# First attention of a fused model: scores in 32-row tiles, row sums from columns of ones, normalisation between two block transposes

### What does this kernel compute?

```python
q = (x @ Wq + bq).reshape(B, S, H, Dh).transpose(0, 2, 1, 3)   # S = 96, H = 12, Dh = 16
k = (x @ Wk + bk).reshape(B, S, H, Dh).transpose(0, 2, 1, 3)
v = (x @ Wv + bv).reshape(B, S, H, Dh).transpose(0, 2, 1, 3)
scores = jnp.einsum('bhqd,bhkd->bhqk', q, k) / SCALE
attn = jax.nn.softmax(scores, axis=-1)
out = jnp.einsum('bhqk,bhkd->bhqd', attn, v)
out = out.transpose(0, 2, 1, 3).reshape(B, S, D)
return out @ Wo + bo
...
h = h + _L0_attn_ref(_layernorm(h, axis=-1), ...)
```

### Which lines change?

The queries and keys stay in groups of 32 rows, two heads of 16 rows each. ScalarE writes the keys twice with a mask, once for the even and once for the odd head of each group, and a score matmul takes one group of 32 rows and both copies: six matmuls of 192 columns, in three row tiles, for four matmuls over 96 rows. The heads are taken in another order (`head_at`), and the host lays out the output weights to suit. The value tiles have columns of ones behind the 16 value columns, so that the values product also gives the row sums. VectorE transposes its result in blocks of 32x32, takes the reciprocal of the sums, multiplies into a packed tile without most of the padding, and transposes back. The separate row sum, the widening on GpSimd, its transposes on TensorE and their copy on ScalarE go, and the output product has two chunks. VectorE's program is written out in full instead of as a loop.

```diff
+TB = T // HPAD
+
+
+def head_at(r, s):
+
+    return HH * (s // 2) + 2 * r + s % 2
+
+
...
-        qk = sb("qk", [HALF, 2, 4, T])
-        kb = sb("kb", [HALF, 2, 2, HH, T])
+        qT = sb("qT", [HALF, 2, 2, T])
+        kT = sb("kT", [HALF, 2, 2, 2, T])
         vv = sb("vv", [T, 4, NH, HPAD])
         p = sb("p", [T, 2, NH, T])
         pT = sb("pT", [T, NG, HG, T])
-        oT = sb("oT", [128, NG, T])
-        rw = sb("rw", [T, 2, NH, HPAD])
-        rT = sb("rT", [128, NG, T])
-        ones = sb("ones", [T, NH])
+        oT = sb("oT", [128, 2, T])
+        turned = sb("turned", [128, NG, TB, HPAD])
+        recip = sb("recip", [128, NG, TB])
+        packed = sb("packed", [128, TB, HG, DH])
...
-            pool.memset(ones[:, :], 1.0).then_inc(s_ones, 1)
-            pool.memset(vv[:, :, :, :], 0.0).then_inc(s_vset, 1)
-            pool.wait_ge(s_ones, 1)
+            pool.memset(vv[:, :, :, :], 1.0).then_inc(s_vset, 1)
+            pool.wait_ge(s_vset, 1)
             pool.memset(xT[HALF:HALF + 1, :, 1, :], 1.0).then_inc(s_set, 1)
...
-            def block_diagonal(b, i):
-                item(pool, s_qks, b)
-                reused(pool, s_sc, b, 2)
-                k = i % 2
-                for hf in range(2):
-                    ins = pool.tensor_tensor(
-                        kb[:, k, hf, :, :], qk[:, k, 2 + hf, :].unsqueeze(1).broadcast_to([HALF, HH, T]),
-                        hmask[:, :].unsqueeze(2).broadcast_to([HALF, HH, T]), ALU.mult)
-                ins.then_inc(s_kb, 1)
-
-            def widen(b, i):
-
-                item(pool, s_rs, b)
-                reused(pool, s_rTp, b, 2)
-                k = i % 2
-                pool.tensor_tensor(rw[:, k, :, :], rs[:, k, :].unsqueeze(2).broadcast_to([T, NH, HPAD]),
-                                   ones[:, :].unsqueeze(2).broadcast_to([T, NH, HPAD]), ALU.mult).then_inc(s_rw, 1)
-
-            steps(pool, B, [(add_bias, 0), (widen, 3), (block_diagonal, 1)])
+            steps(pool, B, [(add_bias, 0)])
 
...
-                reused(act, s_kb, b, 2)
-                act.activation(qk[:, i % 2, :, :], bank_qk, ACT.Copy).then_inc(s_qks, 1)
+                act.activation(qT[:, i % 2, :, :], bank_qk[:, 0:2, :], ACT.Copy)
+                for par in range(2):
+                    ins = act.activation(kT[:, i % 2, :, par, :], bank_qk[:, 2:4, :], ACT.Copy, scale=hmask[:, par:par + 1])
+                ins.then_inc(s_qks, 1)
 
...
-            def r_copy(b, i):
-                item(act, s_rTp, b)
-                reused(act, s_oTs, b, 1)
-                act.activation(rT[:, :, :], bank_rT, ACT.Copy).then_inc(s_rTs, 1)
-
-            steps(act, B, [(exponent, 3), (qk_copy, 1), (v_copy, 1), (p_copy_first, 3), (x_copy, 0), (p_copy_last, 3),
-                           (r_copy, 3)])
+            steps(act, B, [(exponent, 3), (qk_copy, 1), (v_copy, 1), (p_copy_first, 3), (x_copy, 0),
+                           (p_copy_last, 3)])
...
-            def row_sum(b, i):
-                item(v, s_exp, b)
-                v.tensor_reduce(sm[:, i % 2, :], p[:, i % 2, :, :], AX.X, ALU.add).then_inc(s_sum, 1)
-                item(v, s_sum, b)
-                v.reciprocal(rs[:, i % 2, :], sm[:, i % 2, :]).then_inc(s_rs, 1)
-
             def divide(b, i):
                 item(v, s_oTp, b)
-                item(v, s_rTs, b)
                 reused(v, s_op, b, 1)
-                v.tensor_tensor(oT[:, :, :], bank_oT, rT[:, :, :], ALU.mult).then_inc(s_oTs, 1)
-
+                v.transpose(turned[:, :, :, :].rearrange("p r n lane -> p (r n lane)"),
+                            bank_oT.rearrange("p r t -> p (r t)")).then_inc(s_sum, 1)
+                v.wait_ge(s_sum, 3 * b + 1)
+                v.reciprocal(recip[:, :, :], turned[:, :, :, DH]).then_inc(s_sum, 1)
+                v.wait_ge(s_sum, 3 * b + 2)
+                v.tensor_tensor(packed[:, :, 0:NG, :], turned[:, :, :, 0:DH].rearrange("p r n d -> p n r d"),
+                                recip[:, :, :].rearrange("p r n -> p n r").unsqueeze(3).broadcast_to([128, TB, NG, DH]),
+                                ALU.mult).then_inc(s_sum, 1)
+                v.wait_ge(s_sum, 3 * b + 3)
+                v.transpose(oT[:, :, :].rearrange("p c (n lane) -> p n c lane", lane=HPAD),
+                            packed[:, :, :, :].rearrange("p n (c r) d -> p n c (r d)", c=2)).then_inc(s_oTs, 1)
+
+            v.memset(packed[:, :, NG, :], 0.0)
...
-            steps(v, B, [(divide, 4), (row_sum, 3), (residual, 5), (norm_input, 0), (maximum, 2), (subtract, 2)])
+            few_steps(B, [(divide, 4), (residual, 5), (norm_input, 0), (maximum, 2), (subtract, 2)], UNROLL)
...
             def score(b, i):
-                item(pe, s_kb, b)
+                item(pe, s_qks, b)
                 reused(pe, s_sub, b, 1)
-                k = i % 2
-                q = [qk[:, k, hf, :] for hf in range(2)]
-                for hf, h0, n, r, c in ((0, 0, 4, 0, 0), (0, 4, 2, 1, 0), (1, 0, 2, 1, 2), (1, 2, 4, 2, 0)):
-                    mm = pe.matmul(g.ps[0:T, 3 + r, c * T:(c + n) * T], q[hf],
-                                   kb[:, k, hf, h0:h0 + n, :].rearrange("p h t -> p (h t)"), start=True, stop=True)
+                for hf in range(2):
+                    for r in range(NG):
+                        rows = slice(HPAD * r, HPAD * r + HPAD)
+                        mm = pe.matmul(g.ps[0:T, 3 + r, 2 * hf * T:2 * (hf + 1) * T], qT[rows, i % 2, hf, :],
+                                       kT[rows, i % 2, hf, :, :].rearrange("p a t -> p (a t)"), start=True, stop=True,
+                                       tile_position=(HPAD * r, 0))
...
-                    mm = pe.matmul(bank_oT[HPAD * j:HPAD * (j + 1), r, :], vv[:, i, r * HG + j, :], pT[:, r, j, :],
+                    mm = pe.matmul(bank_oT[HPAD * j:HPAD * (j + 1), r, :], vv[:, i, head_at(r, j), :], pT[:, r, j, :],
...
-                reused(pe, s_rTs, b, 1)
...
-                pe.wait_ge(s_rw, b + 1)
-                for r in range(NG):
-                    mm = pe.transpose(bank_rT[:, r, :], rw[:, i % 2, r * HG:(r + 1) * HG, :].rearrange("p h w -> p (h w)"),
-                                      g.ident[0:T, 0:T])
-                mm.then_inc(s_rTp, 1)
...
-                for r in range(NG):
-                    mm = pe.matmul(bank_out, oT[:, r, :], wo[:, r, :], start=(r == 0), stop=(r == NG - 1))
+                for c in range(2):
+                    mm = pe.matmul(bank_out, oT[:, c, :], wo[:, c, :], start=(c == 0), stop=(c == 1))
...
-        "head_mask": np.kron(np.eye(HH), np.ones((DH, 1))).astype(np.float32),
+        "head_mask": np.kron(np.ones((HH // 2, 1)), np.kron(np.eye(2), np.ones((DH, 1)))).astype(np.float32),
...
-    wo = np.zeros((NH, HPAD, D), np.float32)
-    wo[:, :DH] = a["L0_attn_Wo"].reshape(NH, DH, D)
-    q["a0_wo"] = wo.reshape(NH * HPAD, D)
+    wo = np.zeros((2, HG, 2, DH, D), np.float32)
+    heads = a["L0_attn_Wo"].reshape(NH, DH, D)
+    for r in range(NG):
+        for s in range(HG):
+            wo[r // 2, s, r % 2] = heads[head_at(r, s)]
+    q["a0_wo"] = wo.reshape(2 * 128, D)
```

More of the change, by code:

```diff
@@ L177, in build @@
                     g.a0 = dict(wqk=weight("wqk", [HALF + 1, 2, 2 * D]), wv=weight("wv", [HALF + 1, 2, D]),
-                                wo=weight("wo", [128, NG, D]), bo=weight("bo", [T, D]), hmask=weight("hmask", [HALF, HH]),
+                                wo=weight("wo", [128, 2, D]), bo=weight("bo", [T, D]), hmask=weight("hmask", [HALF, 2]),
                                 sl=weight("sl", [NS, D]), sl_scale=weight("sl_scale", [NS, 1]))
@@ L266, in load_attention0 @@
     sp.dma_start(w["wv"][HALF:HALF + 1, 1, :], A["a0_wv"][D:D + 1, :]).then_inc(g.s_w0, 16)
-    sp.dma_start(w["wo"][:, :, :], A["a0_wo"].rearrange("(r p) n -> p r n", r=NG)).then_inc(g.s_w0, 16)
+    sp.dma_start(w["wo"][:, :, :], A["a0_wo"].rearrange("(c p) n -> p c n", c=2)).then_inc(g.s_w0, 16)
     sp.dma_start(w["bo"][:, :], A["a0_bo"].unsqueeze(0).broadcast_to([T, D])).then_inc(g.s_w0, 16)
@@ L418, in attention0 @@
         mx = sb("mx", [T, 2, NH])
-        sm = sb("sm", [T, 2, NH])
-        rs = sb("rs", [T, 2, NH])
         s_w, s_slw = g.s_w0, g.s_slw
[L423 to L428, removed]
+        s_set, s_vset = sem("set"), sem("vset")
+        s_xn, s_bo, s_xTp, s_xTs, s_qkp, s_vp, s_qks, s_vs = (
+            sem(n) for n in ("xn", "bo", "xTp", "xTs", "qkp", "vp", "qks", "vs"))
+        s_sc, s_mx, s_sub, s_exp, s_sum = (sem(n) for n in ("sc", "mx", "sub", "exp", "sum"))
+        s_pTp, s_pTs, s_oTp, s_oTs, s_op, s_res, s_st, s_ln = (
+            sem(n) for n in ("pTp", "pTs", "oTp", "oTs", "op", "res", "st", "ln"))
         s_sl, s_slroot, s_slT = (sem(n) for n in ("sl", "slroot", "slT"))
@@ L437, in attention0 @@
         bank_pT = [g.ps[0:T, 6 + r % 2, 0:HG * T] for r in range(NG)]
-        bank_rT = g.ps[:, 7, 0:NG * T].rearrange("p (r t) -> p r t", t=T)
         block = ctx.enter_context(nc.Block())
@@ L485, in _ @@
```

(1 more changed line is left out.)

### What does the profiler show before the change?

How to read it: one execution, slowest core, us unless ns; L and a number is a source line. 1 busy time by engine, 2 the same in 40 slices (tenths; PEclk the granted TensorE clock), 3 DMA queues, 4 the chain that set the end, 5 groups by cost and what they waited for, 6 DMA issues and landing times. The chain is left out here.

```text
span 1105.9 us, 23004 instructions
## 1 busy us (share of the span) xinstructions
PE 854.4 (77%) x7560; PEld 704.6 (64%) x7561; DVE 603.4 (55%) x1401; ACT 432.1 (39%) x1022; POOL 398.7 (36%) x390
## 2 busy tenths in 40 slices
PE   3599999999977980444445599889157999999994
PEld 2477887878667960222223467667156999999994
DVE  1657777777753610111111668887794656555552
ACT  5245555545554320000001047764442444444442
POOL 1345444454301300000000026674275565555552
PEclk9689999999955575666668789999557999999998
DMA  9490000000000039989994190000432333332331
GB/s 286 133 409 1 1 0 0 0 0 0 1 1 2 2 113 364 368 361 355 338 336 114 32 399 2 0 0 1 132 79 61 51 50 51 52 50 49 53 53 19
DMA packets 38126, 119.42 MB, mean 108 GB/s; under 512 B 7538, under 2 KB 28564, under 8 KB 33716
## 3 DMA queue, kind: packets, MB, share of 16 engines
q1 hardware_dynamic: 25108, 104.40, 25.6%
q0 software_dynamic: 10848, 12.67, 7.1%
q10 hardware_dynamic: 2112, 1.57, 1.0%
HBM read 105.87 MB, written 11.14 MB: 106 GB/s over the span
## 5 line engine op out<-in xcount | busy, mean ns | idle before, releaser
L1029 PE MATMUL psum<-flat,m_yT 64*32 64x384 f32 x624 | 48.0, 671 | 104.3 <-issue 103.0
L1646 POOL DMA_INDIRECT out_h<-x_ys,idx x55 | 87.3, 1587 | 98.9 <-ACT x_ys L1671 79.3
L1770 PE MATMUL psum<-w_pairs,x_h_hi 128*128 x330 | 101.7, 370 | 1.1 <-DVE x_h_lo L1698 1.1
L1029 PEld LDWEIGHTS psum<-flat,m_yT 64*32 64x32 f32 x624 | 17.7, 143 | 130.0 <-issue 130.0
L986 DVE COPY f_hid<-psum 128x384 f32<-128x384 f32 x16 | 8.9, 558 | 148.7 <-PE psum L1029 148.7
L1222 POOL MEMSET b_ones<- 96x96 f32 x1 | 0.2, 178 | 242.8 <-POOLq L122 242.8
L1772 PE MATMUL psum<-w_pairs,x_h_lo 128*128 x330 | 82.8, 251 | 0.0
L1698 DVE TENSOR_TENSOR x_h_lo<-psum,x_h_hi 128x384 fp32r<-128x384 f32 x110 | 56.3, 553 | 38.8 <-ACT x_h_hi L1667 36.8
L464 POOL TENSOR_TENSOR a_kb<-a_qk,a_hmask 96x576 f32<-96x576 f32 x64 | 72.2, 1147 | 6.2 <-ACT a_qk L497 6.2
L622 PE MATMUL psum<-a_kb,a_qk 96*96 96x384 f32 (+1 forms) x256 | 67.7, 407 | 0.0
L550 DVE TENSOR_REDUCE a_mx<-psum 96x12 f32<-96x1152 f32 x32 | 43.3, 1354 | 41.8 <-PE psum L622 41.8
(11 more groups left out here) (274 smaller groups left out, 2460.2 us busy)
## 6 DMA issues: line engine op xcount, KB each, us to landing
flat<-in_slot_w SPq DMA_DIRECT2D x27, 2304.0 KB, 21.7
ring_last<-in_slot_w SPq DMA_DIRECT2D x5, 2304.0 KB, 27.9
flat<-in_moe_w SPq DMA_DIRECT2D x1, 10752.0 KB, 29.7
flat<-in_x_patches SPq DMA_DIRECT2D x4, 1536.0 KB, 14.6
out_h<-flat SPq DMA_DIRECT2D x1, 2304.0 KB, 12.2
xtab<-flat SPq DMA_DIRECT2D x4, 576.0 KB, 4.0
m_y<-in_fc_b SPq DMA_DIRECT2D x1, 1536.0 KB, 18.4
m_y<-f_y2g ACTq DMA_DIRECT2D x16, 96.0 KB
```

What stands on the lines that cost most here:

```text
L1029: mm = pe.matmul(b_h[n][r][B * c:B * (c + 1), :], g.yT[rows, k, SC * gr + c, :], w1[c // 2][rows, c % 2, k, n * N2:(n + 1) * N2], start=(k ...
L1646: pool.indirect_dma_start(out=A["out"][:, :], out_offset=bass.IndirectOffsetOnAxis(ap=g.idx[:, i:i + 1], axis=0), in_=ys[:, i % 2, :], in_ ...
L1770: pe.matmul(b_y[u % 2], h_hi[:, k, :], g.w_pairs[:, :, k, bass.ds(e, 1), :].rearrange("p two a d -> p two (a d)"), start=(k == 0), stop=False)
```

### What were the times without the change?

| | |
|---|---|
| timed, median of three runs | 1104.42 us |
| profiled execution, its own time | 1107.96 us |
| its span | 1105.9 us |
| busy over the span: TensorE, VectorE, ScalarE, GpSimd | 854.4, 603.4, 432.1, 398.7 us |
| window 200 to 300 us, inside the first attention: TensorE, VectorE, ScalarE, GpSimd busy | 98.89, 74.45, 51.83, 45.96 us |
| granted clock of TensorE in that window | 1.00 |
| granted clock of TensorE, 320 to 330 us, in the stage behind | 0.50 |

### What was predicted before the run?

TensorE was taken to bound the first attention: 7.70 us per sample falls to about 6.0 by its list, taken as 6.2 with VectorE as tight; 32 times 1.5 us saves 48 us, giving 1057 us, range 1044 to 1084.

### Did it help?

The kernel now needs 3.5% less time.

The changed kernel takes 1066.49 us (median, 1064.07 to 1077.18) against 1104.58 us in the same comparison: ratio 0.965, 95% interval 0.962 to 0.968, 38.1 us less. The spans of the profiled executions are 1063.7 and 1105.9 us, 42.2 us apart. The timed runs of the changed kernel spread over 13 us; the one of 1077.18 us had a mean granted clock of 0.817, the other three 0.829 to 0.831, and as it left no trace it stays open where it lost the clock.

The account below looks back on a forecast made before the run.

Parts of the forecast that it names:

- TensorE bounds the stage: First attention: TensorE is busy throughout in its steady part at clock 1.00, 7.70 us per sample, 32 samples about 246 us.
- Scores 1.3 us shorter: Scores on TensorE: three tiles of 32 rows run side by side, 0.8 us in place of 2.11 us per sample.
- Output product 0.33 us shorter: Output product on TensorE: two chunks instead of three save a third of its 1.22 us, about 0.33 us.
- The turns of the row sums are worth 0.1 us only: Three transposes on TensorE go, saving 0.1 us, as the third values product waits for ScalarE's copy in any case.
- VectorE becomes as tight as TensorE, 5.9 to 6.1 us: VectorE in the first attention: new normalisation takes 1.8 us, its sample 5.9 to 6.1 us with waits, as tight as TensorE.
- 6.2 us per sample, 48 us in all: First attention: a sample takes 6.2 us, saving 1.5 us for each of 32 samples, 48 us.
- Without overlap still 15 us faster: Score tiles on TensorE: if the row tiles do not overlap, only some 15 us are gained.
- The slower case, a clock of 0.50 from shorter bursts with gaps: TensorE, first attention: granted clock falls to 0.50, a sample takes about 11.5 us, the kernel about 1225 us; slower chance 0.05.

### Why was the prediction right, and where its steps were off?

The main cause of the gain: three score tiles, each on its own 32 rows of TensorE, run at the same time, and TensorE's list of work sets the time of the stage. The scores take 0.83 us per sample in place of 1.94, which is 1.11 of the 1.35 us by which a sample shrank (7.70 to 6.35). With the same six products all on one group of rows, the scores filled 2.19 us of TensorE instead of 0.90, and a sample took 7.63 us at full clock, only 0.07 less than before the change. That kernel took 1137.5 us, 30 us more than before the change, as TensorE also lost clock.

- **TensorE bounds the stage.** Right, before and after. After the change its only gap with a named releaser is 0.27 us per sample, and 0.62 us more work on VectorE left the sample at 6.35 us. The Trainium skill, TensorE: Matmul & The Clock Gate, section "Part 3: Packing small matmuls — row/col tiling", reports 3.07 times for four row tiles of 32 rows and 512 columns. The trace agrees in kind: for three tiles of 192 columns, the same instructions took 2.12 us from their start to the next block on one row group and 0.83 us on three, 2.6 times less.
- **Scores 1.3 us shorter.** Right in mechanism, oversized: 1.11 us. The prediction subtracted its 0.8 us for the tiles from the busy time of the old scores, 2.11 us, of which the end overlaps the next block; start to start it was 1.94 us before and 0.83 after.
- **Output product 0.33 us shorter.** Right: 0.32 us.
- **The turns of the row sums are worth 0.1 us only.** Right: 0.06 us, as TensorE waits for ScalarE's copy in that place. Three turns that nobody reads, put back there, cost 0.05 us per sample, where their own time was 0.40.
- **A cost that was left out.** 0.14 us per sample comes back around the tiled scores: 0.10 us between the turns of the scores and the first score tile, 0.04 us at the turns of the input behind. With whole score matmuls and the rest of the change that first stretch was 0.67 us, with the tiled scores alone 0.75. So it goes with the tiles; what in them costs it was not measured by itself.
- **VectorE becomes as tight as TensorE, 5.9 to 6.1 us.** Wrong. The new chain of four operations took 1.49 us (202.27 to 203.76) and not 1.8: its waits on its own results, which the prediction put at 0.15 us each, cost about 0.03. The prediction's own terms for VectorE come to 5.5 us; the 0.4 to 0.6 us on top, for other waits, stood on no row. Measured, VectorE was busy 24.19 and 23.21 us in two stretches of 30 us, 4.9 to 5.1 us per sample, and idled 1.05 us per sample ahead of its maximum.
- **6.2 us per sample, 48 us in all.** It was 6.35. The prediction's list for TensorE summed to 6.0 us, 0.35 too little, and an allowance for a tight VectorE that is not tight made up 0.2 of that. So it was luck that brought the forecast of 1057 us so near: the list alone gives some 1050. The span fell by 42.2 us and the median by 38.1, to 1066.5.
- **Without overlap still 15 us faster.** Wrong. With all score products on one row group the kernel was 30 us slower than before. A sample at full clock took 7.63 us, since the scores took 2.12 us start to start, more than the old 1.94; and the granted clock fell to 0.91 on the mean, some 30 us by itself.
- **The slower case, a clock of 0.50 from shorter bursts with gaps.** It did not come: 1.00 from 60 to 240 us. The run on one row group did fall to 0.50 at times, but not by gaps: its TensorE was busy 38.63 of 40 us, against 38.09 in the changed kernel, which kept 1.00.

The two halves of the change are not simply added. With the tiled scores alone the kernel took 1086.5 us, 19.8 less: the sample fell to 6.95 us only, since TensorE then lost, from 130 to 245 us, some 0.13 us per sample waiting for VectorE, which has the 1.35 us row sum in its list, and 0.14 us for the sums widened on GpSimd. With the normalisation and the two output chunks alone it took 1097.5 us, 8.7 less (7.32 us per sample). Together they make 1.35 us per sample, 0.22 more than the sum of both. The prediction gave the new normalisation nearly no value of its own beyond the output product; with short scores, the change around it is also worth the 0.22 us of waits that it takes away (1.35 less 0.75 and 0.38). VectorE's program, written out in full in the changed kernel and a loop in the one with the tiled scores alone, changed along with it, and its share of the 0.22 us was not separated.

### What carries over to other kernels?

Where a product has few contraction rows and TensorE is the bound, put its parts on different groups of 32 rows and check in the timeline that several start together. Take the gain start to start, not from busy times, and ask which engine stops the shorter loop: here the tiles paid in full only together with the shorter work on VectorE and GpSimd. Work on the bounding engine that sits in a wait for another engine brings little when it is removed and costs little when it is added: 0.06 and 0.05 us here, for 0.40 us of turns.

### What was not expected of the hardware?

- The order in which the tiles are issued did not matter. With both products of a row group issued one after the other, three instructions still started together at 205.82 us and the sample took 6.36 us. With all products on one row group, the second instruction started 0.24 us after the first, so those that started together were on different rows. The Trainium skill, TensorE: Matmul & The Clock Gate, section "Part 3: Packing small matmuls — row/col tiling", says that matmuls keep strict order. By that, the two instructions of each product and the second product on the same rows would have held up the other groups; the measurement differs, and it decides.
- TensorE can lose its clock while it is busy: with the score products on 32 rows, one at a time, its busy time was 38.63 of 40 us and the granted clock 0.91. In 2 us of them it was busy throughout at 0.50, and eight of 18 samples took 8.99 to 9.26 us in place of 7.63. With the same products side by side it was busy 38.09 of 40 us at 1.00, and with whole ones 98.89 of 100 us at 1.00 too. What in the narrow products brings the clock down stays open.
- A transpose of 128x288 in blocks of 32x32 on VectorE took 483 ns, little more than the multiply of the same size before, 457 ns.
